# Eight row buffers in the first normalisation, and an earlier request for the first shared weights, in a macaron MoE-attention-MoE layer

### What is the reference?

```python
# x: (8, 2048, 1024) float32; experts: 32 of width 512, 4 per token; 2 shared ones of width 512
x = x + 0.5 * ffn(layernorm(x))       # first stage of experts
x = x + attention(layernorm(x))       # one head of 128, causal
x = x + 0.5 * ffn(layernorm(x))       # second stage of experts, same weights

def ffn(t):
    scores = sigmoid(t @ router.T)
    # 4 groups of 8 experts; the 2 groups with the highest sum of their top two; then top 4 of 32
    w = 2.5 * picked_scores / picked_scores.sum()
    mixed = sum over the 4 picked of w * (silu(t @ gate[e].T) * (t @ up[e].T)) @ down[e].T
    shared = (silu(t @ shared_gate.T) * (t @ shared_up.T)) @ shared_down.T
    return mixed + shared
```

### Which lines change?

The normalised rows of the first normalisation go to eight buffers `xr`: the three of before, three parts of `hfm` and the two halves of `xgT`. Each buffer has a semaphore of its own for its stores. ScalarE, at tile u of 8 or more, waits for the transposition and the store of tile u - 8, where it waited for those of tile u - 3. Three parts of `hfm` are also the output of the shared steps 2 to 7, so VectorE waits, ahead of steps 2, 4 and 6, for both stores of the buffer in question. Gate and up of the first shared expert are asked for when the last piece of `x` has landed, gate and up of the second after the row write of the twelfth tile, and the down weights right behind. The other two normalisations keep their buffers.

```diff
@@ build_program
+    xr = xg[0:3] + [hfm[:, 1024 * i:1024 * (i + 1)] for i in (1, 2, 3)] + [
+        xgT[:, 1024 * i:1024 * (i + 1)] for i in range(2)]
@@ pe_ln_tile
-        xl = xg[t % 3]
+        xl = xr[t % 8] if n == 0 else xg[t % 3]
@@ dve_shared
+            if inv == 0 and q in (2, 4, 6):
+                v.wait_ge(S[f"l0_{q // 2 + 2}"], 32)
@@ act_ln
-                if u >= 3:
+                if n == 0 and u >= 8:
+                    s.wait_ge(S["ln_tr"], u - 7)
+                    s.wait_ge(S[f"l0_{u % 8}"], 16)
+                elif n >= 1 and u >= 3:
                     s.wait_ge(S["ln_tr"], TT * n + u - 2)
...
-                if n != 1 and u >= 3:
-                    s.wait_ge(S[f"ln_st{p}"], 16 * (LNS[p] * (n // 2) + u // 3))
+                if n == 2 and u >= 3:
+                    s.wait_ge(S[f"ln_st{p}"], 16 * (u // 3))
...
-                s.activation(out=xg[p],
+                s.activation(out=xr[u % 8] if n == 0 else xg[p],
@@ pool_sparse
         for p in range(3):
-            g.wait_ge(S[f"ln_st{p}"], 16 * LNS[p] * (inv + 1))
+            if inv == 1:
+                g.wait_ge(S[f"ln_st{p}"], 16 * LNS[p])
+        for r in range(8):
+            g.wait_ge(S[f"l0_{r}"], 32)
@@ pool_program
+        g.wait_ge(S["s_x7"], 16)
+        pool_shared_w(g, 0, 0, 8192, "gu")
         g.wait_ge(S["ln_x"], TT - 4)
-        pool_shared_w(g, 0, 0, 8192, "gu")
-        g.wait_ge(S["ln_x"], TT)
         pool_shared_w(g, 1, 0, 8192, "gu")
         pool_shared_w(g, 0, 8192, 12288, "dn")
         pool_shared_w(g, 1, 8192, 12288, "dn")
@@ sp_ln
+            done = f"l0_{t % 8}" if n == 0 else f"ln_st{p}"
             sy.dma_start(out=xln_d[128 * t:128 * (t + 1), :],
-                         in_=xg[p]).then_inc(S[f"ln_st{p}"], 16)
+                         in_=xr[t % 8] if n == 0 else xg[p]).then_inc(S[done], 16)
```

More of the change, by code:

```diff
@@ L59 @@
     "mg_ld0", "mg_ld1", "mg_ld2", "mg_xa", "mg_xb", "mg_acc",
+    "l0_0", "l0_1", "l0_2", "l0_3", "l0_4", "l0_5", "l0_6", "l0_7",
     "at_pj", "at_pc", "at_mx", "at_m", "at_hl", "at_mt", "at_mr",
```

### Where does the old version spend its time?

One profiled execution on the slowest core, in us unless ns is written; L12 is line 12 of the kernel. 1 busy time (PEld: TensorE's weight loads), 2 busy tenths in 40 slices (PEclk: granted clock), 3 DMA queues, 4 the chain that ended last, 5 costly groups with the idle time before them and its releaser, 6 DMA issues.

```text
span 2328.4 us, 29951 instructions; the slowest of 8 cores (2288.9 to 2328.4 us)
## 1 busy us (share of the span) xinstructions
PE 1726.5 (74%) x9739; PEld 851.0 (37%) x9739; DVE 869.3 (37%) x1497; ACT 564.2 (24%) x910; POOL 624.8 (27%) x710
## 2 busy tenths in 40 slices
PE   2888867887878888942575788979898989889500
PEld 1444433443434444421322343434444444444200
DVE  5566212221222222228556766312222222222266
ACT  5200112221221222226634400012222222222100
POOL 0000134333333444410100100134444444444100
PEclk9999989998998999975686799989999999999755
DMA  8997489999999999859896799979999999999398
GB/s 229 140 142 147 91 177 193 198 191 199 197 199 196 203 213 230 232 131 335 217 126 112 102 134 128 199 185 217 209 235 233 227 217 226 240 220 241 123 319 320
DMA packets 119206, 458.30 MB, mean 197 GB/s; under 512 B 44549, under 2 KB 44677, under 8 KB 97554
## 3 DMA queue, kind: packets, MB, share of 16 engines
q0 software_dynamic: 89040, 349.42, 77.8%
q1 hardware_dynamic: 27842, 98.57, 12.2%
q10 hardware_dynamic: 2176, 8.39, 1.2%
HBM read 1393.69 MB, written 158.33 MB: 667 GB/s over the span
## 4 chain that ended last, share of the span: by engine, by line
PE 42%; DMA 39%; DVE 11%; issue 5%; ACT 3%; ACTq 1%; DVEq 0%; SPq 0%; POOLq 0%
DMA wT<-wall,idxwi 19%; PE pa L392 10%; PE pa L403 8%; PE pb L372 8%; DMA wT<-pout_d 7%; DMA xfm<-wall,idxwi 6%; DMA x_sb<-wall,idxwi 5%; PE pb L322 5%; DVE x_sb L923 3%; PE pa L304 2%; PE pb L347 2%; PE pa L292 2%; DMA xln_d<-xln 1%; PE pb L356 1%; DVE wT L780 1%
## 5 line engine op out<-in xcount | busy, mean ns | idle before, releaser
L892 DVE COPY hfm<-pb 128x512 bf16<-128x512 bf16 x192 | 81.6, 425 | 816.1 <-PE pb L356 785.6
L392 PE MATMUL pa<-wT,xgT 128*128 128x512 bf16 x912 | 244.1, 416 | 120.4 <-DMA wT<-wall,idxwi 117.9
L1058 ACT ACTIVATE sG<-pa 128x512 bf16<-128x512 f32 x192 | 114.6, 597 | 546.0 <-PE pa L392 535.1
L907 DVE TENSOR_TENSOR sG<-pa,sG 128x512 bf16<-128x512 f32 x192 | 132.8, 692 | 238.7 <-PE pa L403 220.1
L403 PE MATMUL pa<-wT,xgT 128*128 128x512 bf16 x912 | 217.7, 382 | 0.0
L372 PE MATMUL pb<-wT,hfm 128*128 128x512 bf16 x912 | 215.4, 379 | 0.0
L923 DVE SCALAR_TENSOR_TENSOR x_sb<-wT,w4a,x_sb 128x1024 f32<-128x1024 f32 x128 | 164.4, 1284 | 94.4 <-DMA wT<-pout_d 84.1
L392 PEld LDWEIGHTS pa<-wT,xgT 128*128 128x128 bf16 x912 | 92.1, 104 | 251.3 <-issue 164.0
L1048 ACT COPY spool<-pb 128x512 f32<-128x512 f32 x156 | 91.2, 585 | 231.9 <-PE pb L372 230.8
L1048 ACT COPY xfm<-pb 128x512 f32<-128x512 f32 x152 | 89.0, 585 | 233.8 <-PE pb L372 229.1
L392 PE MATMUL pa<-xfm,xgT 128*128 128x512 bf16 x336 | 94.8, 433 | 64.7 <-DMA xfm<-wall,idxwi 64.7
(11 more groups left out here) (230 smaller groups left out, 2382.4 us busy)
## 6 DMA issues: line engine op xcount, KB each, us to landing
wT<-wall POOLq DMA_DIRECT2D x38, 2048.0 KB
wT<-pout_d SPq DMA_DIRECT2D x22, 2048.0 KB, 16.3
wcache<-wall POOLq DMA_DIRECT2D x32, 1024.0 KB, 83.5
xfm<-wall POOLq DMA_DIRECT2D x14, 2048.0 KB
x_sb<-wall POOLq DMA_DIRECT2D x12, 2048.0 KB
wT<-wcache POOLq DMA_DIRECT2D x24, 1024.0 KB
wT<-pout_d SPq DMA_DIRECT2D x20, 1024.0 KB, 13.8
wT<-wall POOLq DMA_DIRECT2D x14, 1024.0 KB
```

The source lines that it names most:

```text
L392: i_ = te.matmul(pGU[k % 2][:, 0:512], xT[:, 128 * kk:128 * (kk + 1)], wL[b][:, 512 * kk:512 * (kk + 1)], start=(kk == 0), stop=(kk == KC ...
L907: v.tensor_mul(out=hb[q], in0=pGU[2 + q][:, 0:512], in1=sG[:, 512 * q:512 * (q + 1)]).then_inc(S["sp_mul"], 1)
L1058: s.activation(out=sG[:, 512 * q:512 * (q + 1)], in_=pGU[q][:, 0:512], func=AF.Silu).then_inc(S["sp_act"], 1)
```

### How fast was the old version?

| what | value |
|---|---|
| median of three runs | 2324.96 us |
| the profiled execution's own time | 2330.0 us |
| its span, first to last instruction, slowest core (core 3) | 2328.4 us |
| spans of the eight cores | 2288.9 to 2328.4 us |
| PE busy | 1726.5 us (74%) |
| DVE busy | 869.3 us (37%) |
| ACT busy | 564.2 us (24%) |
| POOL busy | 624.8 us (27%) |
| chain that ended last | PE 42%, DMA 39%, DVE 11%, issue 5%, ACT 3% |

### What happened to the run time?

The kernel now needs 0.52% less time.

Seven runs after the change have a median of 2315.84 us, seven before it one of 2326.54 us, 10.7 us apart. The ratio is 0.9948 (95% interval 0.9934 to 0.9961), which is 12.1 us, between 9.1 and 15.4. The forecast was 2311.5 us, 13.5 us less than before.

The account below looks back on a forecast made before the run. The prediction took the end of the first normalisation to be bound by a row buffer, not an engine: 15 us gained less 1.5 us lost gives 13.5 us, so 2325 becomes about 2311.5 us, range 2303 to 2320 us.

Parts of the forecast that it names:

- The binding wait goes, and VectorE sets the pace: End of first normalisation: eight buffers remove ScalarE's 11.53 us store wait; VectorE's statistics then pace it, routing some 15 us earlier.
- x has landed at 33 to 35 us: First shared weights, asked for when x has landed, take about 17.9 us and land at 51 to 54 us.
- 1 to 2 us are lost: First shared step: 1 to 2 us charged for waiting on its weights or on a store that VectorE now waits for.
- The early weights might slow the row stores: First normalisation: early weight loads slow the row stores or the last of x; part of the rival ending about 2324 us.
- The rival outcome: Expert stage, bound by transfers, refills the head start with longer waits; about 2324 us; within 0.2% 0.15, slower 0.05.
- The start moves everything behind it: Behind the first shared step, shared steps, spills and expert loads release one another, so all move earlier; 13.5 us in sum.

### Why was the prediction right, and which of its terms was off?

The prediction said that the end of the first normalisation was bound by a row buffer whose store had not landed, that eight buffers would free it, that the routing would start 15 us earlier, that 1 to 2 us of it would be lost again, and that the rest would reach the end: 13.5 us. The kernel became faster by 12.1 us (ratio 0.9948, 0.9934 to 0.9961), and the median of 2315.84 us lies in the range of 2303 to 2320 us.

The main cause is the one that it named: ScalarE no longer waits for the store of a row buffer, 11.53 us in one piece and 17 us in all on the slowest core before the change. After the change ScalarE waits for no store on any core. With the eight buffers alone, the weights asked for as before, the kernel took 2339.52 us against 2339.54 us with the whole change and 2354.44 us without it, on one chip. With the early request alone, on the three old buffers, it took 2363.32 us. On that chip the mean span of the eight cores became 13.9 us shorter with the buffers alone, 15.4 us shorter with both, and 9.1 us longer with the request alone.

- *The binding wait goes, and VectorE sets the pace; last row write at about 48 us, routing at 51 to 52 us.* They came at 48.17 and 51.92 us, the routing 14.95 us earlier on core 3 and 14.47 us in the mean of eight cores. Two numbers sufficed: a tile passes every 2.2 us, so a store eight tiles back has some 16 us to land, and the stores that this concerns, those of the first eight tiles, issued up to 31.2 us, took 6.4 to 9.4 us to land.
- *x has landed at 33 to 35 us, so the first weights land at 51 to 54 us, when the routing matmuls end.* This step was off. On core 3 `x` had landed only at 37.0 us, the weights were asked for at 37.51 us and landed at 55.7 us, 18.2 us later (52.1 to 56.9 us on the eight cores); the first shared step began at 57.02 us. The trace of before already held the landing: the last load of `x` was issued at 7.6 us and took 28.5 us, which makes 36.1 us, where the median of the eight loads, 18.8 us, says nothing of the last. The duration of 17.9 us, taken from a row, was right.
- *1 to 2 us are lost to late weights or to a store that VectorE waits for.* The loss was 1.6 us ahead of the first shared step in the mean, but its cause was mostly another, so that the size came out is in part luck: TensorE paused in the middle of the routing matmuls, on seven of eight cores for 0.42 to 2.35 us, 1.1 us in the mean of the eight, with no releaser that the profile names. The prediction had no term for this; the likely cause, the transfer of TensorE's instructions, stands in the last section. Late weights showed on two cores, with 1.4 and 1.0 us, 0.3 us in the mean. The store on VectorE cost 1.86 us on core 3 alone, the slowest one, and little in the mean: with seven buffers laid out so that VectorE waits for no store, the stretch from the first shared step to the first down projection took 33.63 us in the mean of the cores, against 33.93 with the whole change on the same chip.
- *The early weights might slow the row stores.* They did, from 2.0 to 2.6 us or 13.5 to 16.5 us before to 19.7 to 56.9 us for the last six stores, but with eight buffers no row write needs them. That is why the request must not come without the buffers, while the buffers can do without the request. The rival outcome, a head start absorbed by the routed experts' longer waits for their weights, did not come about: 13.2 us of it stand at the first routed block and 13.9 us at the end, in the mean of the cores.
- *The start moves everything behind it.* The first routed block starts 13.2 us earlier in the mean, and the mean span of the cores is 13.9 us shorter. The time goes by the slowest core of each run, and 12.1 us is what it kept; the difference lies inside the interval (9.1 to 15.4 us).

### What carries over to other kernels?

Where an engine waits for a buffer whose store is under way, set the age of the store that n buffers would wait for (n times the pace of the tiles) against the longest landing in the trace, and ask for landings beside the bulk loads, not for the median. Here a bulk load that was asked for earlier lengthened every small store issued behind it: give the stores their slack first, then move the load. The head start at the beginning carried through here, where the stages behind it are released by one another, though some are bound by transfers: those transfers start earlier too. And a wait that is taken away can uncover another that ended inside it, as the pause of TensorE below seems to be.

### What did the runs show of the hardware?

A store of 256 KB from SBUF to DRAM landed 2.0 us after its issue with no load under way, after 13.5 to 16.5 us beside one weight load of 2 MB in bf16, and after 19.7 to 56.9 us beside a line of four weight loads of 1 to 2 MB and eight more transfers of 1 MB. The Trainium skill, "DMA: Bandwidth & Descriptors", section "Issuing engines are not separate DMA queues", says that transfers issued by different engines interleave on the same 16 DMA engines; the stores, issued by SyncE, and the weights, issued by GpSimd, agree with it, since the queue of another engine did not shield them.

TensorE stopped after the 70th of the 128 routing matmuls in all kernels in which they ran at about 52 us, and in none in which they ran at 62 to 83 us. Eight cores of the kernel with the buffers alone paused for 0.42 to 2.90 us; these are the rows of the timeline of its core 0:

```profile
50.90 2.03 PE L256 MATMUL pb<-rwT,xfm 128*128 128x32 bf16 x70 [0.69 <-ACT xfm L1027]
55.82 1.71 PE L256 MATMUL pb<-rwT,xfm 128*128 128x32 bf16 x58 [2.90 <-issue]
```

The DMA records beside it name a likely cause. One queue, q8, carries instructions, in packets of 16 KB; the DMA view of the same core, 53 to 54 us, has one, and its record lies from 53.42 to 54.36 us:

```profile
q8 instruction: 1, 0.02, 5.9%
```

On all 32 cores of the four kernels that pause, TensorE goes on 1.2 to 1.6 us after the end of such a packet, while the pauses themselves range from 0.15 to 2.90 us. On the 16 cores of the two kernels that don't pause, the packet had ended 7.7 to 11.5 us before the routing matmuls began, while TensorE still stood idle behind the missing row buffer. So TensorE most likely waited for its own next instructions, whose transfer runs on the same DMA engines as the weights, and the old wait had hidden that. The trace doesn't say what the packet holds or for which engine, and no run isolates it, so the cause is argued and not shown.
